# A two-layer cross-attention: middle stage, second attention and last stage written as one block

### What is the reference?

```python
def layer0(x, ctx):                       # x [32, 56, 256], ctx [32, 1500, 256]
    q = (ln(x) * ln1_w + ln1_b) @ q_w + q_b            # 16 heads of 16
    k, v = ctx @ k_w + k_b, ctx @ v_w + v_b
    attn = softmax(where(mask, q @ k.T / sqrt(16), MIN))
    hidden = (attn @ v) @ cproj_w + cproj_b + x
    y = gelu_tanh((ln(hidden) * ln2_w + ln2_b) @ fc_w + fc_b)   # 256 -> 1024
    return hidden + y @ proj_w + proj_b

def layer1(x, ctx):
    q = x @ Wq + bq                                    # 32 heads of 8
    k, v = ctx @ Wk + bk, ctx @ Wv + bv                # 8 key/value heads
    attn = softmax(q @ k.T / sqrt(8) + mask2)          # mask2 [32, 1, 56, 1500], per query row
    return ln((attn @ v) @ Wo + bo + x) * gamma + beta

out = layer1(layer0(x, ctx), ctx)                      # all float32
```

### What does the change do?

The functions of the middle stage, the second attention and the last stage become one function, `fused1`. It steps through the slots of the second attention; tables say at which slot of a pair of batches (32 slots, 112 tokens) each step of the token stages is put: in pair p's slots lie the middle stage of pair p + 1 and the last stage of pair p - 1. The middle stage of pair 0 lies in front, beside the first projections. All these steps, and the projections, use one PSUM bank. The value products of a unit come in two groups of six, with nine buffers of exponents for six. Weights are loaded in four groups, each with a semaphore of its own; the key rows of the first two units are issued from SyncE and ScalarE. The residual rows stay on chip. The reciprocal root is made on VectorE by iteration; GELU is Square and Tanh on ScalarE with two operations on VectorE. Some bias additions go to GpSimd. Loops over batches are written out.

```diff
-def attention1(nc, q_stack, ctx_t, amask, wk, bk, wv, ones_d, eye_d, i2_d, ident_d, o_t):
+def fused1(nc, d):
...
-    NP = 6
+    NP = 9
...
+    KV_AT = {1: 0, 4: 1, 6: 2, 19: 0, 21: 1, 23: 2}
+    KV_FIRST = {1: (0, 0), 3: (0, 1), 5: (0, 2), 11: (1, 0), 15: (1, 1), 16: (1, 2)}
+    T_AT = {11: 0, 12: 1, 13: 2, 24: 0, 26: 1, 28: 2}
+    T_FIRST = {18: 0, 19: 1, 20: 2}
+    MID = {"sums": 0, "o_t": 2, "cproj": 3, "y_t": 7, "fc0": 8, "fc1": 9, "proj": 14, "x_t": 16, "q": 17}
+    MID_FIRST = {"sums": 0, "o_t": 2, "cproj": 4, "y_t": 6, "fc0": 7, "fc1": 8, "proj": 12, "x_t": 13, "q": 14}
+    LAST = {"sums": 18, "o_t": 20, "oproj": 22}
...
+        def middles(p, stage, at):
+            return (p + 1,) if (MID_FIRST if p < 0 else MID)[stage] == at and p + 1 < PAIRS else ()
+
+        def projections(b, at):
+            if b < 0:
+                return (KV_FIRST[at],) if at in KV_FIRST else ()
+            return ((b + 2, KV_AT[at]),) if at in KV_AT and b + 2 < B else ()
+
+        def transposes(b, at):
+            if b < 0:
+                return ((0, T_FIRST[at]),) if at in T_FIRST else ()
+            return ((b + 1, T_AT[at]),) if at in T_AT and b + 1 < B else ()
+
+        def lasts(p, stage, at):
+            return (p - 1,) if p >= 1 and LAST[stage] == at else ()
...
+        weights = [(w_sb[:, :, 0, :], d["wk"].rearrange("(k p) n -> p k n", p=128)),
+                   (w_sb[:, :, 1, :], d["wv"].rearrange("(k p) n -> p k n", p=128)),
+                   (bkv[0:64, :], d["bk"][:]), (ident[:], d["ident"][:])]
+        mid_weights = [(gather0[:], d["gather0"][:]), (bv0[:], d["bv0"][:]),
+                       (wc[:], d["wc"].rearrange("(k p) n -> p k n", p=128)), (bc[:], row(d["bc"], D)),
+                       (lw[:], d["lw"][:]), (lb[:], d["lb"][:])]
+        mlp_weights = [(bp[:], row(d["bp"], D)), (bf[:], d["bf"][:]),
+                       (wf[:], d["wf"].rearrange("(k p) n -> p k n", p=128)),
+                       (wp[:], d["wp"].rearrange("(k p) n -> p k n", p=128)), (bq[:], d["bq"][:]),
+                       (wq[:], d["wq"].rearrange("(k p) n -> p k n", p=128)), (i2[:], d["i2"][:])]
+        last_weights = [(gather1[:], d["gather1"][:]), (bv1[:], d["bv1"][:]),
+                        (wo[:], d["wo"].rearrange("(k p) n -> p k n", p=128)), (bo[:], row(d["bo"], D)),
+                        (ga[:], row(d["gamma"], D)), (be[:], row(d["beta"], D))]
...
+        def load_keys(eng, w, groups):
+            s, u, n = w % 4, w % UB, w // UB
+            eng.wait_ge(s_kp, 8 * (n + 1))
+            wait(eng, s_scored, SLOTS * (w - 3))
+            for g in groups:
+                first = PROD[g].start
+                for r in range(6):
+                    eng.dma_start(stack_k[s][first + r:first + 48:6, g, 0:LK],
+                                  k_parts[n % 2][16 * u + g:16 * u + 16:2, K_PART[r], :]).then_inc(s_stack[s], 16)
...
+            load_middle(0)
             sp.wait_ge(s_base, BASES)
             for dst, src in weights:
                 sp.dma_start(dst, src).then_inc(s_weights, 16)
+            load_ctx(0, 0)
...
+            for w in range(2):
+                load_keys(sp, w, range(1))
+            store_queries(sp, 0, range(1))
+            for w in range(2):
+                load_rows(w)
...
+                if p < 0 and at == MID_FIRST["q"] + 1:
+                    store_queries(act, 0, range(1, KT))
...
+                if p < 0 and at == MID_FIRST["proj"]:
+                    load_keys(act, 0, range(1, HK))
+                if p < 0 and at == max(KV_FIRST) + 1:
+                    load_keys(act, 1, range(1, HK))
...
+            def square_fc(p, h):
+                act.wait_ge(s_fx, 4 * (2 * p + h + 1))
+                wait(act, s_mp, p)
+                nc.scalar.activation(act_t[:, 4 * h:4 * h + 4, :], fx[h][:], ACT.Square).then_inc(s_fsq, 1)
+
+            def tanh(p, h):
+                g = act_t[:, 4 * h:4 * h + 4, :]
+                act.wait_ge(s_fw, 2 * p + h + 1)
+                nc.scalar.activation(g, g, ACT.Tanh, scale=GELU_C).then_inc(s_fg, 1)
...
+            def inverse_root(ag, rs, eps):
+                step(nc.vector.tensor_scalar(scaled[0:S], ag[0:S, 1:2], eps, ROOT_SCALE, ALU.add, ALU.mult))
+                dve.wait_ge(s_dv, steps[0])
+                step(nc.vector.tensor_scalar(rs[0:S].bitcast(I32), scaled[0:S].bitcast(I32), 1, None,
+                                             ALU.logical_shift_right))
+                dve.wait_ge(s_dv, steps[0])
+                step(nc.vector.tensor_scalar(rs[0:S].bitcast(I32), rs[0:S].bitcast(I32), -1, ROOT_GUESS, ALU.mult,
+                                             ALU.add))
+                dve.wait_ge(s_dv, steps[0])
+                for three in (3.0, 12.0, 768.0):
+                    step(nc.vector.tensor_scalar(square[0:S], rs[0:S], rs[0:S, 0:1], scaled[0:S, 0:1], ALU.mult, ALU.mult))
+                    dve.wait_ge(s_dv, steps[0])
+                    step(nc.vector.tensor_scalar(rs[0:S], square[0:S], -three, rs[0:S, 0:1], ALU.add, ALU.mult))
...
+            def gelu_argument(p, h):
+                x, g = fx[h], act_t[:, 4 * h:4 * h + 4, :]
+                dve.wait_ge(s_fsq, 2 * p + h + 1)
+                nc.vector.scalar_tensor_tensor(out=g, in0=g, scalar=GELU_A, in1=x[:], op0=ALU.add,
+                                               op1=ALU.mult).then_inc(s_fw, 1)
...
+            bank = [None]
+
+            def bank_free():
+                if bank[0]:
+                    pe.wait_ge(*bank[0])
+
+            def read_by(signal, n):
+                bank[0] = (signal, n)
+
...
+            def middle_fc(p, h):
+                bank_free()
+                pe.wait_ge(s_yt, 2 * p + 2)
+                pe.wait_ge(s_mlp_w, 16 * len(mlp_weights))
+                project_columns(y_t, wf, 4 * h, 4).then_inc(s_fc, 1)
+                read_by(s_fx, 4 * (2 * p + h + 1))
...
+            for b, w, ss, p, at in slots():
+                t = 4 * w + ss + LEAD
+                if unit_in(t // NSS):
+                    max_scores(t // NSS, t % NSS)
+                if unit_in(w):
+                    for j in range(3):
+                        exp_scores(w, 3 * ss + j)
+                for n, c in projections(b, at):
+                    project_kv(n, c)
+                for n, c in transposes(b, at):
+                    transpose_values(n, c)
+                for m in middles(p, "sums", at):
+                    middle_sums(m)
...
+                for m in lasts(p, "sums", at):
+                    last_sums(m)
+                for m in lasts(p, "o_t", at):
+                    last_o_t(m)
+                for m in lasts(p, "oproj", at):
+                    last_oproj(m)
+                if ss == 2 and unit_in(w + 1):
+                    transpose_max(w + 1)
+                for j in range(6):
+                    if ss == 2 and unit_in(w):
+                        use_probs(w, j)
+                    if ss == 0 and unit_in(w - 1):
+                        use_probs(w - 1, 6 + j)
+            for j in range(6):
+                use_probs(NU - 1, 6 + j)
+            last_sums(PAIRS - 1)
+            last_o_t(PAIRS - 1)
+            last_oproj(PAIRS - 1)
...
-    q0, q1 = (scratch(f"q_stack{ly.n}", [ly.ub, 6 * ly.hd, HU, TOK], BF16) for ly in (L0, L1))
-    o_t0, o_t1 = scratch("o_t0", [128, L0.heads // 4, TOK]), scratch("o_t1", [128, L1.heads // 4, TOK])
-    hidden = scratch("hidden", [TOK, D])
+    q0 = scratch("q_stack0", [2, 6 * L0.hd, HU, TOK], BF16)
+    q1 = scratch("q_stack1", [2, 2 * L1.hd, 6, HU, TOK], BF16)
+    o_t0 = scratch("o_t0", [128, L0.heads // 4, TOK])
     w0, w1 = "L0_xattn_", "L1_xattn_"
     first_queries(nc, a["x"], a[w0 + "ln1_w"], a[w0 + "ln1_b"], a[w0 + "q_w"], a[w0 + "q_b"], a["ident"], q0)
     attention0(nc, q0, a["ctx_t"], a["kmask"], a[w0 + "k_w"], a[w0 + "k_b"], a[w0 + "v_w"], a["ones"], a["ident"], o_t0)
-    middle(nc, a["x"], o_t0, a[w0 + "v_b"], a[w0 + "cproj_w"], a[w0 + "cproj_b"], a[w0 + "ln2_w"], a[w0 + "ln2_b"], a[w0 + "fc_w"],
-           a[w0 + "fc_b"], a[w0 + "proj_w"], a[w0 + "proj_b"], a[w1 + "Wq"], a[w1 + "bq"], a["ident"],
-           a["gather0"], hidden, q1)
-    attention1(nc, q1, a["ctx_t"], a["amask"], a[w1 + "Wk"], a[w1 + "bk"], a[w1 + "Wv"], a["ones"], a["eye1"], a["i2"], a["ident"], o_t1)
-    last(nc, hidden, o_t1, a["bv_heads1"], a[w1 + "Wo"], a[w1 + "bo"], a[w1 + "gamma"], a[w1 + "beta"], a["ident"], a["gather1"], out)
+    fused1(nc, {"q_stack": q1, "o_t0": o_t0, "out": out, "ctx_t": a["ctx_t"], "amask": a["amask"], "x": a["x"],
...
```

More of the change, by code:

```diff
@@ L1134, in sb, with two @@
             return ctx.enter_context(nc.sbuf_tensor("a1_" + name, shape, dt))
+        def two(name, shape, dt=F32):
+            return [sb(f"{name}{i}", shape, dt) for i in range(2)]
         def pb(name, shape):
@@ L1194, in keys_in, with unit_in, batch_in @@
             return min(KP, LK - tile * KP)
[L1196 to L1203, removed]
+        def unit_in(w):
```

(227 more changed lines are left out.)

804 lines of the change are left out of this document (320 added, 484 removed).

### Where does the old version spend its time?

The page is one execution under the profiler, slowest core; times in us unless marked ns, Lnnn a source line. Parts: engine busy times, 40 slices in busy tenths (PEclk is TensorE's granted clock), DMA queues, the critical chain, the costliest instruction groups (busy, mean ns, idle before and its releaser), DMA issues. The chain is left out here.

```text
span 3352.6 us, 103743 instructions
## 1 busy us (share of the span) xinstructions
PE 3086.1 (92%) x43360; PEld 1879.2 (56%) x43360; DVE 1948.4 (58%) x4928; ACT 1467.7 (44%) x3254; POOL 1402.6 (42%) x1106
## 2 busy tenths in 40 slices
PE   2899999999999999969739999999999999999977
PEld 1466666666665666646515555555555555555556
DVE  5344444444444444533327777777777777777845
ACT  0133333333333333421116666666666666666640
POOL 0555545555554455400053544455444544345400
PEclk7999999999999999968869999999999999999985
DMA  5777777767777777531043443444434444334332
GB/s 131 163 170 162 162 161 161 162 162 162 162 162 162 162 162 162 120 105 44 23 125 111 117 117 101 115 110 116 116 98 112 116 117 116 98 110 118 81 91 77
DMA packets 319947, 420.68 MB, mean 125 GB/s; under 512 B 187276, under 2 KB 222732, under 8 KB 319480
## 3 DMA queue, kind: packets, MB, share of 16 engines
q1 hardware_dynamic: 259984, 396.81, 47.5%
q10 hardware_dynamic: 59496, 17.24, 2.6%
HBM read 159.35 MB, written 25.69 MB: 55 GB/s over the span
## 5 line engine op out<-in xcount | busy, mean ns | idle before, releaser
L1412 DVE CUSTOM_DVE_ANT_0 a_mx<-a_mx,a_mask_f 128x500 f32<-128x500 f32 x1536 | 1002.6, 708 | 361.2 <-PE a_mx L1435 361.2
L1353 ACT ACTIVATE a_probs<-a_ex 128x448 f32<-128x448 f32 x1536 | 725.1, 545 | 455.9 <-PE a_ex L1452 455.8
L987 DVE TENSOR_REDUCE a_neg_max<-a_mx 128x1 f32<-128x1500 f32 x256 | 440.5, 1721 | 510.3 <-PE a_mx L1012 510.3
L1452 PE MATMUL a_ex<-a_stack_q,a_stack_k 112*128 112x224 bf16 (+1 forms) x3072 | 551.4, 260 | 0.0
L1449 PE MATMUL a_ex<-a_i,a_stack_m 120*128 120x448 bf16 x1536 | 548.0, 357 | 3.7 <-ACT a_stack_q L1362 0.5
L935 ACT ACTIVATE a_probs<-a_ex 128x448 f32<-128x448 f32 x768 | 363.2, 549 | 399.4 <-PE a_ex L1024 399.3
L1078 PE MATMUL a_pj<-a_ctxt,a_w_sb 128*128 128x512 f32 (+1 forms) x768 | 375.9, 612 | 44.8 <-DVE a_identb L956 38.1
L1474 PE MATMUL a_pv<-a_probs,a_v_sb 128*9 128x112 f32 x12288 | 400.0, 260 | 0.0
L1272 POOL TENSOR_SCALAR a_mask_f<-a_mask_f 128x1500 f32<-128x1500 f32 x32 | 127.5, 3986 | 636.2 <-DMA a_mask_f<-in_amask 612.7
L1064 PE MATMUL a_pj<-a_w_sb,a_ctxt 128*128 128x256 f32 (+1 forms) x1536 | 388.6, 396 | 4.4 <-ACT a_v_sb L919 2.7
L1452 PEld LDWEIGHTS a_ex<-a_stack_q,a_stack_k 112*128 112x128 bf16 (+1 forms) x3072 | 302.1, 98 | 144.5 <-issue 1.3
(11 more groups left out here) (139 smaller groups left out, 3460.5 us busy)
## 6 DMA issues: line engine op xcount, KB each, us to landing
a_stack_k<-a_k_parts SPq DMA_DIRECT2D x384, 375.0 KB
a_ctxt<-in_ctx_t SPq DMA_DIRECT2D x64, 1500.0 KB, 6.6
a_stack_k<-a_mask_p SPq DMA_DIRECT2D x256, 164.1 KB
a_stack_k<-a_k_parts SPq DMA_DIRECT2D x1536, 23.4 KB
a_mask_f<-in_amask SPq DMA_DIRECT2D x64, 328.1 KB
o_t<-a_ot_sb ACTq DMA_DIRECT2D x192, 56.0 KB, 3.8
l_ot<-o_t SPq DMA_DIRECT2D x4, 1792.0 KB, 9.4
a_kmask<-in_kmask SPq DMA_DIRECT2D x32, 187.5 KB, 7.5
```

The costliest lines, as they stand in the source:

```text
L987: nc.vector.tensor_reduce(neg_max[w % 2][:, pair:pair + 1], mx[:, :, 0:CH], AX.XY, ALU.max, negate=True).then_inc(s_mxd, 1)
L1353: nc.scalar.activation(probs[(3 * ss + j) % NP][:], ex[j][:, 0:COLS], ACT.Exp).then_inc(s_exp, 1)
L1412: nc.vector.tensor_tensor_reduce(out=mx[j][:, 0:CH], in0=mx[j][:, 0:CH], in1=mask_f[x][:, c * CH:(c + 1) * CH], scale=1.0, scalar=-3.40282 ...
L1452: mm = nc.tensor.matmul(bank[:, g * 4 * LQ:(g + 1) * 4 * LQ], stack_k[s][0:ROWS_EXP[g], g, keys], stack_q[s][0:ROWS_EXP[g], 4 * g:4 * g + ...
```

### How fast was the old version?

| | us |
|---|---|
| median of 3 runs | 3346.68 |
| lowest, highest | 3346.5, 3351.52 |
| profiled execution, its own time | 3354.36 |
| span of its trace | 3352.6 |
| PE busy | 3086.1 (92%) |
| DVE busy | 1948.4 (58%) |
| ACT busy | 1467.7 (44%) |
| POOL busy | 1402.6 (42%) |

### Faster or slower?

Change in run time: +2.5%.

The kernel became slower: 3429.93 us (3425.34 to 3434.57, four runs) against 3346.59 us, a ratio of 1.0251 with an interval of 1.0225 to 1.0277. The profiled execution has a span of 3423.6 us.

The account below looks back on a forecast made before the run. TensorE was taken to bound only the second attention's steady stretches where the change acts. Sum: 1444 + 110 + 1480 + 200 + 15 + 20 = 3269 us of span, so 3263 us predicted, range 3205 to 3315 us.

Parts of the forecast that it names:

- the front and last stages would shrink: Between first attention and steady loop 110 us instead of 312; after the loop a 20 us tail instead of 116.
- The TensorE work that moves into the loop: Second attention's steady stretch: about 200 us of token-stage work join it, from 216 us that include 25 for more loads.
- 15 us for waits on the shared bank and on VectorE: A term of 15 us added to the span for waits on the single shared bank and on VectorE.
- the strongest way to be slower: Slots without value products: TensorE could wait 0.4 us in 256 slots, 100 us, giving 3375 us; overall chance of slower 0.05.

### Why was the prediction wrong?

**The main cause.** All token steps and projections share one PSUM bank. In five places VectorE's program reads that bank one slot after TensorE fills it, behind three maximum reductions, and TensorE's program has another product into the same bank in that very slot. TensorE, which the second attention kept busy 99.7% of the time before, stood 100.1 us for those readers. With the five readings one slot earlier in VectorE's order, the same instructions and the same tables on TensorE, the kernel took 3306.92 us instead of 3429.93, which turns 2.5% slower into 1.2% faster than before.

**That the front and last stages would shrink: right.** Predicted were 110 us from the end of the first attention to the steady loop (312 before) and 20 us for the tail (116 before). Measured were 80 and 24 us. This saved 324 us, 26 more than forecast.

**The TensorE work that moves into the loop: near, once the waits are gone.** I forecast 200 us, from the busy time of the old stages scaled by their clocks and 25 us for more weight loads that I did not work out from rows. In the changed kernel PE's busy time in the loop is 257.5 us above the old loop's 1475.8. With the bank read in time it is 1691.2 us, 215 more than the old loop's, and at a granted clock of 0.99 some of that is slow clock.

**The step that failed: 15 us for waits on the shared bank and on VectorE.** The term had no row behind it. It measured 142.7 us of idle time in the loop: 100.1 us before products into the shared bank, 36.8 us before maximum tiles, and little else. On top of it came slower products, since the granted clock over the loop was 0.97 where the old loop had 1.00. After a wait of 2.33 us four projection records took 3.47 us, with the clock at 0.50; after waits of 0.91 us the same four took 1.98. After another wait of 2.32 us they took 1.98 too, so the products behind a long wait were slow in four of the five cases in 500 us, not in all. The Trainium skill, page "TensorE: Matmul & The Clock Gate", section "What's actually happening", says that the array's default state is the throttled one and that activity releases it; by that rule a wait before the bank can cost more than itself. The trace agrees for the long waits that were followed by the low clock (0.71 over the 5 us around the first of them, 1.00 in the old loop).

I could have read the danger off the tables: the steps in slots 0, 3, 18 and 22 have a projection one slot behind, the step in slot 17 has a gather in slot 18, and VectorE's lines for them say `at - 1`. In the traced case behind slot 0 the sums lay in the bank at 1999.37 us, and VectorE began to read them at 2003.99 us, after three reductions, which started some 0.63 us apart, and the six small steps of the maximum's split. TensorE was ready for the bank at 2002.43 us.

**With the readings in time the term was still too small.** Idle time in the loop was then 64.8 us, of which 60.5 us were waits for the maximum reductions, more than the 36.8 us in the changed kernel. The 100.1 us did not all come back as time: the maximum waits rose by 24 us.

**What I named as the strongest way to be slower: right engine, wrong place.** I feared slots without value products, where three maximum banks would hold TensorE up, and 3375 us. The sum behind it let three reductions take over 2.5 us if they do not overlap; in the trace they overlap and take 2.0 us (2000.99 to 2003.00 us). The kernel before, with only its value products regrouped by six and the transposed maxima one slot earlier as the change has them, took 3365.72 us against 3346.52: 19 us. Groups of three put back into the changed kernel gave 3439.05 us, no gain; with the five readings in time as well, 3317.36 us against 3306.92 with sixes. So the short slots did not make the kernel slow.

**VectorE's added amount of work** is a smaller cause: with the root's six iteration steps left out the kernel took 3406.36 us, 24 us less, about half of the time that these steps take on VectorE (1.64 us, twice in each of fifteen pairs). The waits for the bank stayed. VectorE was idle some 29% of the changed loop (1338.45 of 1876 us busy). It had room on average, and was late at the points where TensorE needed it.

**What stays open.** The kernel with the readings in time is still 44 us above the 3263 us I forecast. Of its 60.5 us of waits for the maximum reductions, 17.6 us are fifteen waits of 0.45 to 3.4 us, one per pair and each right behind the split of that pair's queries on VectorE. The others are at most 0.26 us each. Neither a spread of VectorE's token steps over more slots nor a second bank for the token steps was tried.

### What carries over to other kernels?

When several steps are threaded through a tight loop and share one buffer, list for each step who reads the buffer, where that reading stands in the reader's own in-order program, and who writes the buffer next; a reading placed behind a block of other work can stall the writer, however idle the reader is on average. The Trainium skill, page "DVE: scalar operands, raw-bit mode, write accounting and state across instructions", section "Flops that outlive an instruction", calls VectorE's queue one in-order queue. The timeline of the changed kernel shows what that means here: VectorE stood idle for 2.17 us up to 2000.99 us with the sums in the bank for most of it, and yet the division that frees the bank started at 2003.99 us, as the last of the small steps ahead of it was ending. Busy shares say whether work fits; only the orders of the programs say whether it fits without waits. For a bottleneck engine the price can be higher than the waits: when the five readings were moved, TensorE's idle time in the loop fell by 77.9 us, and its busy time for the same work also fell, by 42.1 us.

### What did the runs show of the hardware that was not expected?

VectorE's operations with two SBUF inputs can vary fourfold: in the changed kernel the second subtraction of the query split, one shape, took from 385 to 1620 ns (duration min, median, max):

```profile
L1704 DVE TENSOR_TENSOR a_q_parts<-a_q,a_q_parts x16: 385/1618/1620, 1494.7 to 3273.0; 128x224 bf16<-128x224 f32 x16
```

The timeline puts GpSimd's subtractions beside it:

```profile
2066.71 3.47 POOL L1392 TENSOR_TENSOR a_split_rest<-a_mask_f,a_stack_m 56x500 f32<-56x500 f32 x3
...
2068.79 0.39 DVE L1703 TENSOR_TENSOR a_q_rest<-a_q,a_q_parts 128x224 f32<-128x224 f32 x1
...
2069.10 1.32 DVE L1704 TENSOR_TENSOR a_q_parts<-a_q,a_q_parts 128x224 bf16<-128x224 f32 x1
```

L1704 ends at 2070.42 us, some 0.2 us after GpSimd's three subtractions end. At 1708.40 us it stood beside a cast of GpSimd's:

```profile
1708.29 1.48 POOL L1394 CAST a_stack_m<-a_split_rest 56x1500 bf16<-56x1500 f32 x1
...
1708.40 1.62 DVE L1704 TENSOR_TENSOR a_q_parts<-a_q,a_q_parts 128x224 bf16<-128x224 f32 x1
```

It ended 0.25 us after the cast. The single short case is the one in front of the loop, where GpSimd was idle for 19.65 us up to 1504.57 us:

```profile
1494.72 0.39 DVE L1704 TENSOR_TENSOR a_q_parts<-a_q,a_q_parts 128x224 bf16<-128x224 f32 x1
...
1504.57 1.43 POOL L1406 CAST a_k_parts<-a_kv 64x1500 bf16<-64x1500 f32 x1 [19.65 <-ACT a_kv L1499]
```

The Trainium skill, page "GPSIMD Engine Reference", section "Specifications", lists GpSimd's SBUF interfaces as shared with VectorE, with contention for VectorE instructions that have two SBUF inputs; the rows above fit that, though no run here varied GpSimd's work to show it. The other fifteen took 1.32 or 1.62 us, once per pair. With the five readings in time, TensorE is seen to wait behind them:

```profile
2035.48 1.16 DVE L1703 TENSOR_TENSOR a_q_rest<-a_q,a_q_parts 128x224 f32<-128x224 f32 x1
2036.56 1.32 DVE L1704 TENSOR_TENSOR a_q_parts<-a_q,a_q_parts 128x224 bf16<-128x224 f32 x1
2037.92 1.21 DVE L1706 TENSOR_TENSOR a_q_parts<-a_q_rest,a_q_parts 128x224 bf16<-128x224 f32 x1
...
2039.84 0.38 PE L1782 MATMUL a_mx<-a_stack_k,a_stack_q 48*128 48x500 bf16 x1 [1.22 <-DVE a_pair_max L1611]
```

The three subtractions of one query split took 3.65 us here, where each took 0.39 us with GpSimd idle; the next maximum reduction started behind them, and TensorE stood for 1.22 us. No run moved GpSimd's work away from them, so what that would win is not known.
